# A second attention with a wider schedule, deeper rings and its causal mask added by TensorE

**Profiler page.** One profiled execution on the slowest core, in us unless ns is written; L12 is line 12 of the kernel. 1 busy time (PEld: TensorE's weight loads), 2 busy tenths in 40 slices (PEclk: granted clock), 3 DMA queues, 4 the chain that ended last, 5 costly groups with the idle time before them and its releaser, 6 DMA issues. The chain is left out here.

```text
span 1300.4 us, 22324 instructions
## 1 busy us (share of the span) xinstructions
PE 994.4 (76%) x5824; PEld 709.0 (55%) x5825; DVE 719.5 (55%) x2391; ACT 510.2 (39%) x1151; POOL 437.5 (34%) x598
## 2 busy tenths in 40 slices
PE   5889889888716999999256877658853199999980
PEld 3554555545315888888123444334432188888870
DVE  4666776666453666666354464345322366666655
ACT  2355554545413555555113322222221055555540
POOL 0133544555471333333132233343243223333330
PEclk8598898888857999999676777666665599999995
DMA  5332323232211111111223321321100111111106
GB/s 155 77 75 73 84 64 89 75 84 65 68 50 29 43 43 41 41 44 37 61 72 85 89 55 41 81 65 23 45 23 27 41 36 42 42 42 43 41 24 194
DMA packets 82151, 78.35 MB, mean 60 GB/s; under 512 B 15021, under 2 KB 59702, under 8 KB 82084
## 3 DMA queue, kind: packets, MB, share of 16 engines
q1 hardware_dynamic: 69156, 58.58, 17.9%
q0 software_dynamic: 8704, 16.87, 4.1%
q10 hardware_dynamic: 4224, 2.10, 0.6%
HBM read 28.87 MB, written 21.18 MB: 38 GB/s over the span
## 5 line engine op out<-in xcount | busy, mean ns | idle before, releaser
L1166 POOL DMA_INDIRECT by_token<-sb_y_out,sb_to_row x144 | 141.4, 982 | 336.5 <-DVE sb_y_out L1158 306.8
L1115 PE MATMUL ps_ey<-sb_w_all,sb_h_hi 128*128 x576 | 144.6, 284 | 3.2 <-DVE sb_y_out L1158 3.2
L1116 PE MATMUL ps_ey<-sb_w_all,sb_h_lo 128*128 x576 | 144.1, 280 | 0.0
L1143 DVE TENSOR_TENSOR sb_h_lo<-ps_eh,sb_h_hi 128x512 fp32r<-128x512 f32 x144 | 99.6, 692 | 48.6 <-ACT sb_h_hi L1126 48.6
L1149 DVE SCALAR_TENSOR_TENSOR sb_h<-ps_eg,sb_up 128x512 f32<-128x512 f32 x144 | 99.6, 692 | 28.6 <-PE ps_eg L1107 22.2
L1115 PEld LDWEIGHTS ps_ey<-sb_w_all,sb_h_hi 128*128 128x128 f32 x576 | 108.3, 188 | 10.4 <-issue 4.1
L1116 PEld LDWEIGHTS ps_ey<-sb_w_all,sb_h_lo 128*128 128x128 f32 x576 | 108.7, 189 | 6.5
L1133 ACT COPY sb_y_low<-ps_ey 128x128 f32<-128x128 f32 x144 | 38.3, 266 | 163.4 <-PE ps_ey L1116 163.4
L1129 ACT COPY sb_up<-ps_eu 128x512 f32<-128x512 f32 x144 | 84.6, 588 | 19.3 <-PE ps_eu L1104 2.8
L1126 ACT CAST sb_h_hi<-ps_eh 128x512 fp32r<-128x512 f32 x144 | 84.6, 587 | 17.3 <-PE ps_eh L1095 10.6
L1095 PE MATMUL ps_eh<-sb_ident,sb_h 128*128 128x128 f32 x576 | 87.9, 275 | 2.7 <-DVE sb_h L1149 2.7
(11 more groups left out here) (342 smaller groups left out, 2312.1 us busy)
## 6 DMA issues: line engine op xcount, KB each, us to landing
sb_xg<-gathered SPq DMA_DIRECT2D x144, 64.5 KB, 1.8
sb_q_stack_a<-sb_q_hi_a SPq DMA_DIRECT2D x128, 64.0 KB, 2.0
sb_w_raw_a<-in_w_ffn SPq DMA_DIRECT2D x19, 256.0 KB, 4.6
sb_q_stack_a<-sb_q_lo_a SPq DMA_DIRECT2D x64, 64.0 KB, 2.0
sb_halves_b<-by_token SPq DMA_DIRECT2D x16, 256.0 KB, 3.1
sb_k_stack_b<-sb_k_hi_b SPq DMA_DIRECT2D x32, 128.0 KB, 2.5
sb_q_stack_b<-sb_q_hi_b SPq DMA_DIRECT2D x32, 128.0 KB, 2.9
sb_parts_out<-by_token SPq DMA_DIRECT2D x16, 256.0 KB, 5.0
```

The source lines that it names most:

```text
L1115: pe.matmul(ps_y[:, 0:2 * D], h_hi[:, k, cols], W_all[:, w_d], start=(c == 0), stop=False)
L1116: mm = pe.matmul(ps_y[:, 0:2 * D], h_lo[:, k, cols], W_all[:, w_d], start=False, stop=(c == FC - 1))
L1143: dve.tensor_tensor(h_lo[:, k, :], ps_h[:], h_hi[:, k, :].bitcast(F32), ALU.subtract).then_inc(hl_done, 1)
L1166: pool.indirect_dma_start(by_token, bass.IndirectOffsetOnAxis(ap=to_row[:, k:k + 1], axis=0), y[:, k, :], None, bounds_check=2 * TOKENS - ...
```

**Timings so far.**

| | us |
|---|---|
| median of 3 runs (1299.68 to 1306.98) | 1302.47 |
| profiled execution | 1302.58 |
| its span in the profile | 1300.4 |

**Computes.**

```python
def attn_b(x, wq, wk, wv, wo):          # T = 512, 2 heads of 64
    q, k, v = split_heads(x @ wq.T) * s, split_heads(x @ wk.T) * s, split_heads(x @ wv.T)
    q, k = rope(q), rope(k)
    energy = einsum('bhtd,bhld->bhtl', q, k) + mask      # causal: 0 or -inf
    return (softmax(energy) @ v) merged @ wo.T

def ffn(x, Wr, Wg, Wu, Wd):             # 8 experts, the best 2 of each token
    k_w, k_ids = normalised top 2 of softmax(x @ Wr.T)
    return sum over both: k_w * (relu(x @ Wg[e].T) * (x @ Wu[e].T)) @ Wd[e].T

x = x + attn_a(layernorm(x)); x = x + ffn(layernorm(x))
x = x + attn_b(layernorm(x)); x = x + ffn(layernorm(x))
```

**Patch.** Second attention (`b`): the table of units is spread. Preparation begins at unit -92 instead of -72, the scores for the maxima come 26 units ahead of the transposed ones instead of 16 and one group every 4 units instead of 2. The queries' and keys' stacks get three slots instead of two, the gathered rows and their row numbers two instead of one, and the loaded expert outputs (`halves`) two; the new slots lie in the place of the last two experts' weights. Of the eight banks, the transposed scores have one instead of two and the shared work three instead of two. The transposed input of the router no longer lies in a rotation buffer. The causal mask for the maxima is no longer added by VectorE: TensorE adds it to the diagonal block as a product of a bfloat16 identity with a bfloat16 mask, and VectorE takes a plain maximum.

First attention (`a`): the weights of all eight experts are split during it, one piece every 6 units instead of 8; the halves of the last two experts go out to `w_spill` in device memory, and come back by one DMA at the end of each attention. The work on them at its end is gone. Values, final product, router and scatters are placed some units earlier, values wait for the groups that they read and not for all, and the probability ring has 16 places instead of 20.

```diff
...
+        w_spill = nc.dram_tensor("w_spill", (P, (E - EARLY) * EXPERT), F32, kind="Internal").ap()
...
             GROUPS = 10 if A else 5
             ST_STEP = 1 if A else 4
-            S_STEP = 1 if A else 2
-            LEAD = 16
+            S_STEP = 1 if A else 4
+            LEAD = 16 if A else 26
             PASSES = ((3 * DV, 3 * DV + 1),) if A else ((P, P), (DV, DV + 1))
             ROW = PASSES[-1][0]
-            RING_S = 3 if A else 2
+            RING_S = 3
             RING_V = 3
-            RING_P, OWN_P = (20, 8) if A else (7, 7)
-            RING_R = 2 if A else 1
-            PIECES = 3 * EARLY
-            COPIES = 3
-            K_COPIES = 3
-            VALUES = 11 if A else 20
-            STACK = -20 if A else -23
-            MAX_T, NEG = (-5, -4) if A else (-6, -5)
+            RING_P, OWN_P = (16, 4) if A else (6, 6)
+            BANKS_S, BANKS_ST, BANKS_M = (2, 2, 2) if A else (2, 1, 3)
+            LATE = 0 if A else 1
+            LN_LAG = 4 if A else 5
+            PIECES = 3 * E
+            PIECE_STEP = 6
+            VALUES = (8, 10, 9, 11, 12, 13) if A else (13, 14, 17, 21, 18, 22)
+            Z_TAKEN, Z_FIXED, Y_TAKEN = (11, 13, 14) if A else (22, 24, 25)
+            STACK = -20 if A else -35
+            MAX_T, NEG = (-5, -4) if A else (-7, -5)
 
             FOLD = -30
-            FIRST, LAST = -48 if A else -72, 20 * (BATCH - 1) + 62
-
-            PREP = (dict(xt=-40, q0=-34, v=-31, k=-27, q1=-24) if A else
-                    dict(load=-70, part0=-52, part1=-51, xt=-38, qa=-35, qb=-34, ka=-33, kb=-32, v=-31, q_rope=-34, k_rope=-32))
-            SEND = {f"send{i}": 54 + (i if A else i // 2) for i in range(8)}
-            BATCH_STEPS = dict(stats=-48, aggr=-47, lnexp=-46, newton=-45, norm=-44, **PREP,
-                               fin=30, add=31, r_norm0=37 if A else 39, r_norm1=38 if A else 40, rt=41 if A else 42, logit=43, score=45, choose0=45, choose1=46,
-                               choose2=47, choose3=48, pair=48, choose4=49, weigh0=50, count=51, weigh1=52, place0=52,
-                               place1=53, weigh2=53, **SEND)
+            FIRST, LAST = -52 if A else -92, 20 * (BATCH - 1) + 64
+
+            PREP = (dict(stats=-52, aggr=-51, lnexp=-50, newton=-49, norm0=-44, xt=-40, q0=-34, v=-31, k=-27, q1=-24) if A else
+                    dict(load=-91, part0=-82, part1=-81, stats=-70, aggr=-69, lnexp=-68, newton=-66, norm0=-56, norm1=-55,
+                         xt=-52, qa=-49, qb=-46, ka=-43, kb=-42, v=-34,
+                         q_add=-44, q_split=-43, q_rest=-42, k_add=-40, k_split=-39, k_rest=-38))
+            AFTER = (dict(fin=27, add=28, r_norm0=33, r_norm1=34, rt=37, rows=37, logit=39, score=41, choose0=41, choose1=42, choose2=43,
+                          choose3=44, pair=44, choose4=45, weigh0=46, count=47, weigh1=48, place0=48, place1=49, weigh2=49) if A else
+                     dict(fin=27, add=28, r_norm0=35, r_norm1=36, rt=38, rows=40, logit=41, score=43, choose0=43, choose1=44, choose2=45,
+                          choose3=46, pair=46, choose4=47, weigh0=48, count=49, weigh1=50, place0=51, place1=52, weigh2=52))
+            BATCH_STEPS = dict(**PREP, **AFTER)
             BANK_ROUNDS = (("xt", "q0", "v", "k", "q1") if A else ("xt", "qa", "qb", "ka", "kb", "v")) + ("fin", "rt", "logit", "count")
             ORDER_0 = dict(q0=-34, k=-33, q1=-32, v=-31) if A else {}
+
+            def send_at(tau):
+
+                return [(n, i) for n in range(BATCH) for i in range(2 * TPB) if tau == 20 * n + i + (
+                    (60 if n == BATCH - 3 else 51) if A else (53 if n == BATCH - 1 else 63))]
...
+                    over = nc.alloc_sbuf_tensor_at("sb_over_b", [P, 4 * H * SEQ], F32R, offset=w_at + 4 * EARLY * EXPERT)
+                    halves = nc.alloc_sbuf_tensor_at("sb_halves_b", [P, 2, 2, TPB, D], F32,
+                                                     offset=w_at + 4 * EARLY * EXPERT + 16 * H * SEQ)
+                    q_ring, k_ring = ([T(f"{w}_stack{a}", [P, RING_S - 1, H, SEQ], F32R) for a in range(2)] for w in "qk")
+                    q_stack, k_stack = ([[ring[a][:, k, :, :] for k in range(RING_S - 1)] +
+                                         [over[:, (i + a) * H * SEQ:(i + a + 1) * H * SEQ].rearrange("p (h n) -> p h n", n=SEQ)]
+                                         for a in range(2)] for i, ring in ((0, q_ring), (2, k_ring)))
+                    ident_b, causal_b = T("ident_b", [P, P], BF16), T("causal_b", [P, P], BF16)
                     cos, sin = T("cos", [P, SEQ]), T("sin", [P, SEQ])
                     rot = [T(f"rot{a}", [P, SEQ]) for a in range(3)]
-                    xn, xrT = rot[0][:].rearrange("p (t d) -> p t d", d=D), rot[1][:]
-                    halves = T("halves", [P, 2, TPB, D])
+                    xn, xrT = rot[0][:].rearrange("p (t d) -> p t d", d=D), T("xrT", [P, SEQ])[:]
...
-                rows = T("rows", [P, RING_R, 2, TPB, XROW])
+                rows = T("rows", [P, 2, 2, TPB, XROW])
...
-                at_sum, at_row = T("at_sum", [P, 2, TPB]), T("at_row", [P, 2, TPB], U32)
-
-                ps_s = [psum(f"s{i}{kind}", on) for i in range(2)]
-                ps_st = [psum(f"st{i}{kind}", on) for i in range(2)]
+                at_sum, at_row = T("at_sum", [P, 2, TPB]), T("at_row", [P, 2, 2, TPB], U32)
+
+                ps_s = [psum(f"s{i}{kind}", on) for i in range(BANKS_S)]
+                ps_st = [psum(f"st{i}{kind}", on) for i in range(BANKS_ST)]
                 ps_y, ps_z = psum(f"y{kind}", on), psum(f"z{kind}", on)
-                ps_m = [psum(f"m{i}{kind}", on) for i in range(2)]
+                ps_m = [psum(f"m{i}{kind}", on) for i in range(BANKS_M)]
...
+                def spill(sp, piece):
+
+                    e, k = divmod(piece - 3 * EARLY, 3)
+                    for to, half in zip(in_expert(w_spill, e, k), (w_hi, w_lo)):
+                        sp.dma_start(to, raw_shape(piece, half[:]).bitcast(F32)).then_inc(spilled, 16)
...
                     def scores(q, j):
-                        slot, out, k = GROUPS * q + j, ps_s[(GROUPS * q + j) % 2], q % RING_S
+                        slot, out, k = GROUPS * q + j, ps_s[(GROUPS * q + j) % BANKS_S], q % RING_S
                         what, heads = parts(j)
+                        if not A and slot == 0:
+                            pe.wait_ge(masks_set, 1)
                         if what == "big":
                             pe.wait_ge(stacked[heads[0]], stack_count(heads[0], q))
-                        wait(pe, s_free, slot - 1)
+                        wait(pe, s_free, slot + 1 - BANKS_S)
                         for h, qt, col in spans(j):
                             for a, (rows_in_s, _) in enumerate(PASSES):
-                                mm = pe.matmul(out[:, col:col + (qt + 1) * P], q_stack[a][0:rows_in_s, k, h, bass.ts(qt, P)],
-                                               k_stack[a][0:rows_in_s, k, key(h), 0:(qt + 1) * P],
-                                               start=(a == 0), stop=(a == len(PASSES) - 1))
+                                mm = pe.matmul(out[:, col:col + (qt + 1) * P], q_stack[a][k][0:rows_in_s, h, bass.ts(qt, P)],
+                                               k_stack[a][k][0:rows_in_s, key(h), 0:(qt + 1) * P],
+                                               start=(a == 0), stop=(A and a == len(PASSES) - 1))
+                            if not A:
+                                mm = pe.matmul(out[:, col + qt * P:col + (qt + 1) * P], ident_b[:], causal_b[:], start=False, stop=True)
                         mm.then_inc(s_full, 1)
 
...
-                        slot, out, k = GROUPS * q + j, ps_st[(GROUPS * q + j) % 2], q % RING_S
+                        slot, out, k = GROUPS * q + j, ps_st[(GROUPS * q + j) % BANKS_ST], q % RING_S
                         if j == 0:
                             pe.wait_ge(max_in, 16 * (q + 1))
-                        wait(pe, st_free, slot - 1)
+                        wait(pe, st_free, slot + 1 - BANKS_ST)
...
+                        ready = {0: H, 1: 2 * H, 2: GROUPS}[kts[0]] if A else {0: 3, 1: 4, 2: GROUPS}[kts[0]]
+                        pe.wait_ge(masked, GROUPS * q + ready)
                         out = ps_z if sums else ps_y
                         if piece == 0:
-                            pe.wait_ge(masked, GROUPS * (q + 1))
...
                             if r is not None:
                                 if half == 0:
-                                    act.wait_ge(ln_ready, r + 5)
-                                    wait(act, rows_in, 16 * 2 * TPB * (r - RING_R + 1))
-                                ins = normalise(r + 4, range(TPB + 2 * half, TPB + 2 * half + 2), lambda t: rows[:, r % RING_R, 0, t, 0:D])
+                                    act.wait_ge(ln_ready, r + LN_LAG + 1)
...
-                        group = group_at(tau, -LEAD, S_STEP)
```

(104 more changed lines are left out.)

101 lines of the change are left out of this document (50 added, 51 removed).

**Effect.** The edit saved 10.6% of the run time.

| | before | after |
|---|---|---|
| median us | 1303.97 (4 runs, 1299.68 to 1306.98) | 1166.26 (4 runs, 1161.84 to 1169.78) |
| span of the profiled execution | 1300.4 | 1168.0 |

The ratio is 0.894, with a 95% interval of 0.890 to 0.899: 137.7 us less, faster by more than twice the 62 us that was forecast, and outside the range of 1195 to 1285 us.

The account below looks back on a forecast made before the run. TensorE, held by waits between engines and a low clock, was taken as the bound: 57 us from the second attention's middle, about 10 from the first's tail, about 5 given back, net 62, hence 1240 us, 8 in 10 between 1195 and 1285.

Parts of the forecast that it names:

- The single row buffer makes ScalarE wait, and that is removed: Second attention: ScalarE waits 74.3 us, seven times, for the previous batch's scattered rows; a second buffer slot answers this.
- The fed share of the middle: Second attention's middle: TensorE 0.85 busy at clock 0.80, so 218 us instead of 275, 57 less.
- TensorE's work: Second attention's middle: 138 us at full clock, some 148 with 64 mask products, those at most 22 us in float32.
- TensorE's idle time comes back as a low clock: Second attention's middle: waits leave TensorE busy 199.66 of 275 us, and its granted clock at 0.69.
- Work taken from VectorE is partly off the path: Second attention: VectorE drops 64 accumulator reads, 8.9 us, only partly on the path.
- About 10 us from the end of the first attention: First attention's 55 us end: splitting the last six weight pieces earlier takes about 10 us from it.
- Spills, two reloads and fuller queues give back about 5 us: Weight spills, two reloads and fuller queues: a cost of about 5 us against the gains.
- The strongest rival: Second attention: waits merely move, preparation 20 units earlier lengthens the 75 us filling by some 25, 1327 us; slower overall 0.09.
- Waits on one bank for transposed scores: Second attention, part of the rival: waits merely move, with one bank left for transposed scores; no size of its own.

**Why the prediction was wrong.**

Main cause: the seven batches between the first and the last attention output of the second attention fell from 262.9 to 152.5 us, 110.4 of the 132.4 us that the span lost. Waits of TensorE on other engines went, and its clock rose with them. The runs part this in three large steps, each on top of the one before:

| kernel | seven batches us | step | TensorE busy us | idle us | clock |
|---|---|---|---|---|---|
| before | 262.9 | | 188.0 | 74.9 | 0.67 |
| with two row buffers (and values one unit earlier, one probability place less) | 221.9 | -41.0 | 162.2 | 59.7 | 0.76 |
| and values that wait only for the masks of what they read | 192.5 | -29.4 | 161.7 | 30.8 | 0.82 |
| after, with the old table of units | 189.7 | -2.8 | 163.0 | 26.7 | 0.81 |
| after | 152.5 | -37.2 | 139.7 | 12.8 | 0.91 |

The last step is the wider table as a whole; no part of it was tried alone. With the old table TensorE waited 11.0 us in these batches for VectorE's choice of experts, which the router's counting products read, and 7.0 us for the row of maxima that a DMA brings; after, 0.2 us and none. The place of the scatters is not shown to be part of the gain: with the old table, whose scatters go two to a unit, TensorE waited 2.0 us for masks, less than the 7.5 of after. But the wide table needs its scatters spread: with all eight scatters of a batch issued at one unit the seven batches took 188.0 us, 35.5 more, and nearly all of the step was lost.

- *The single row buffer makes ScalarE wait, and that is removed.* Right. ScalarE waited 74.3 us in seven waits for scattered rows before, and 8.4 us after. A second buffer, with values one unit earlier and one probability place less, brought 41.0 us in the seven batches, and the kernel before fell from 1296.9 to 1254.5 us. The 74.3 us weren't all to be had: TensorE itself waited only 24.3 us for the router's rows, and with two buffers it waited 42.1 us for masks.
- *The fed share of the middle: busy 0.85 at a clock of 0.80, after busy 0.73 at 0.69.* This is the step that failed, and it is the term of the sum that was mis-sized. The forecast took 148 us of work at full clock over 0.68, hence 218 us instead of 275. Measured in the seven batches: busy 139.67 of 152.5 us, 0.92, at a clock of 0.91, so 0.83. With 0.83 the same 148 us take 178 us, 40 us less than forecast. The ceiling was taken from the first attention (0.90 busy at 0.88) and a margin put under it, without asking which waits would remain. Two more parts of the diff take waits away: the finer wait for masks, which acts in the second attention as in the first and was worth 29.4 us, and the wider table, worth 37.2 us. Neither stood in the sum as a term of its own. Nor did TensorE's own waits in the seven batches before, of which 17.9 us were for masks and 17.0 us for the row of maxima.
- *TensorE's work: 138 us at full clock, with the mask products some 148.* The 138 is right and the 10 us added to it are too much. The middle of after has 151.17 x 0.91 = 138 us. 138 us over 0.83 are 166 us, where 165 were measured, so this term made 12 of the 53 us by which the middle came out shorter than forecast. The mask products took 7.7 + 7.5 = 15.2 us at 241 and 233 ns, of at most 22 forecast; but they are about three quarters of the 305 ns of a float32 product of that size in the same kernel, and not half. Without them TensorE's busy time in the seven batches was 134.95 us, only 4.7 less.
- *TensorE's idle time comes back as a low clock.* Right in direction. From before to after the seven batches lost 62 us of idle time and 48 us of busy time, as the clock rose from 0.67 to 0.91. But the rate isn't fixed: the second buffer took away 15.2 us of idle time and 25.8 us of busy time, the finer wait 28.9 us of idle time and only 0.5 of busy time. Nor does the idle total set the clock alone. With all eight scatters at one unit TensorE was idle 25.2 us of 188.0 at a clock of 0.78, with two row buffers and the finer wait 30.8 us of 192.5 at 0.82. Why is open. The Trainium skill, TensorE: Matmul & The Clock Gate, section What's actually happening, says that the engine is throttled by default and that activity releases it, between 1.2 and 2.4 GHz; the runs agree in direction.
- *Work taken from VectorE is partly off the path.* It was rightly left out of the sum. With the mask back on VectorE the kernel took 1163.04 us against 1166.26: no difference.
- *About 10 us from the end of the first attention.* Right in size and wrong in place. The experts start at 385.3 instead of 397.6 us. From the last attention output to the experts it took 42.1 us before and 42.9 after, although the splitting of weights there was gone. The first attention ends earlier because its first output comes at 69.6 instead of 77.2 us and its outputs follow each other in 272.8 instead of 278.3 us.
- *Spills, two reloads and fuller queues give back about 5 us.* Little of it is seen. The two passes of the experts, with the final addition, took 1.3 us more together, and none of TensorE's waits in the profile of after is for reloaded weights.
- *The strongest rival: a longer filling, for 1327 us.* It didn't happen. Filling took 88.6 us instead of 91.8, although preparation starts 20 units earlier. TensorE was busy 50.88 of 80 us in its window instead of 34.36 of 75. That the added units are filled with work of later batches, which had to be done anyway, is the likely reason and not tested. Draining fell from 47.8 to 40.0 us.
- *Waits on one bank for transposed scores.* None that counts: TensorE's weight loads waited 1.2 us for the exponentials in the whole stage.

Shown is the worth of the row buffer with its two side changes, of the finer wait on top of it, and of the table as a whole on top of both, that eight scatters at one unit cost 35.5 us, and that the mask's engine doesn't matter. Inferred only: that the early start of the first attention comes from its moved values and statistics, which parts of the table bring its 37.2 us, and how much of the 29.4 us of the finer wait stems from issuing the values one unit earlier, which the smaller probability ring asked for. In the kernel before as it was, TensorE's wait for masks was 17.9 us.

The Trainium skill, Perfetto Trace Analysis, section Optimization Strategy, says that the same gap repeating on the engine that should be saturated can mean too few buffers. The first third of the gain is such a case, and the trace agrees: TensorE waited 24.3 us in six waits for rows of ScalarE, which itself waited 10.6 us a batch for its buffer. The second third was a gap of the same regular kind, about 6 us a batch on TensorE, and no buffer was missing there: a wait was coarser than the data that it guarded.

**What to carry to other kernels.**

Where several in-order engines are coupled and none is full, don't estimate the gain from the largest wait, nor from a neighbour's occupancy with a margin: take the work of the busiest engine at full clock (here 127 us for seven batches, 123 to 133 by kernel) as the floor, an estimate, list every wait, buffer and queue position that the diff touches, and ask of each what it holds back once the others are gone. Look at queue order as at buffers: eight DMA issues of 1 us in a row before a 0.4 us mask cost 5 us a batch against the same issues one to a unit, nine units later, with masks between them. An experiment that removes a buffer may have to move instructions too, so it wants a control that moves them alone.

**What the runs showed of the hardware.**

A scatter of 128 rows in the second attention holds GpSimd for 963 to 970 ns on average, with one row buffer or two, spread or with all eight at one unit, and the engine's next instruction follows 0.3 us later if it is another scatter. The reload of 3072 KB by one DMA during the second attention was issued at 815.8 us and landed in 9.8 us. In the window from 800 to 825 us, which holds most of it and stack transfers besides, the DMA share was 0.67 and TensorE was busy 22.35 of 25 us. A bfloat16 product of 128 columns that adds the mask took 233 to 241 ns, beside 305 ns for a float32 product of the same size in the same kernel, and 345 ns in the kernel before, at the lower mean clock.
